# Spreading a row block's small VectorE operations over two steps, in a two-convolution and block-prediction kernel

**Profile.** One profiled execution on the slowest core, in us unless ns is written; L12 is line 12 of the kernel. 1 busy time (PEld: TensorE's weight loads), 2 busy tenths in 40 slices (PEclk: granted clock), 3 DMA queues, 4 the chain that ended last, 5 costly groups with the idle time before them and its releaser, 6 DMA issues. The chain is left out here.

```text
span 5051.6 us, 61251 instructions
## 1 busy us (share of the span) xinstructions
PE 4943.2 (98%) x21048; PEld 3978.0 (79%) x21048; DVE 4356.3 (86%) x3619; ACT 2630.0 (52%) x2481; POOL 2958.8 (59%) x1102
## 2 busy tenths in 40 slices
PE   8999999999999999899999999999999999999998
PEld 7787777878787877777788888888888888888886
DVE  6778888888889889999888888888888888888876
ACT  4455555555555555455555555555555555555553
POOL 3243444444444446677666666666666666666665
PEclk9999999999999999999999999999999999999999
DMA  4566665666666656666578888888888888888864
GB/s 129 159 179 176 182 174 150 160 152 162 158 161 159 161 150 166 158 178 175 167 232 261 250 260 262 260 257 253 262 259 254 260 259 255 261 254 256 260 175 130
DMA packets 675193, 1032.47 MB, mean 204 GB/s; under 512 B 206907, under 2 KB 272443, under 8 KB 674875
## 3 DMA queue, kind: packets, MB, share of 16 engines
q1 hardware_dynamic: 674034, 1028.41, 72.0%
q10 hardware_dynamic: 840, 0.07, 0.0%
HBM read 546.32 MB, written 403.88 MB: 188 GB/s over the span
## 5 line engine op out<-in xcount | busy, mean ns | idle before, releaser
L584 POOL TENSOR_TENSOR xl_a<-xt_a,xh_a 128x1024 fp32r<-128x1024 f32 x584 | 1463.7, 2506 | 1960.3 <-ACT xh_a L656 1952.7
L752 PE MATMUL P<-xh_a,w1hn 128*128 128x512 f32 x3456 | 1375.4, 398 | 76.1 <-ACT P L664 71.5
L940 DVE TENSOR_TENSOR diff_a<-yt_a 128x1024 f32<-128x1024 f32 x584 | 1374.9, 2354 | 62.7 <-DMA d_scratch<-diff_a 60.2
L752 PE MATMUL P<-hh_a,w2hn 128*128 128x512 f32 x3456 | 1369.3, 396 | 7.0 <-ACT P L673 3.8
L754 PE MATMUL P<-xl_a,w1hn 128*128 128x512 f32 x3456 | 1372.1, 397 | 0.0
L756 PE MATMUL P<-hh_a,w2ln 128*128 128x512 f32 x3456 | 1370.4, 397 | 0.0
L756 PE MATMUL P<-xh_a,w1ln 128*128 128x512 f32 x3456 | 1368.8, 396 | 0.0
L754 PE MATMUL P<-hl_a,w2hn 128*128 128x512 f32 x3456 | 1365.9, 395 | 0.0
L664 ACT ACTIVATE P<-P,bias,keep 128x1024 f32<-128x1024 f32 x576 | 677.6, 1176 | 1261.9 <-PE P L756 916.0
L594 POOL TENSOR_TENSOR ot_a<-yt_a,rt_a 128x1024 f32<-128x1024 f32 x365 | 1199.1, 3285 | 104.1 <-DVE yt_a L932 103.7
L673 ACT ACTIVATE P<-P,bias,keep 128x1024 f32<-128x1024 f32 x576 | 678.0, 1177 | 1074.1 <-PE P L756 1074.1
(11 more groups left out here) (118 smaller groups left out, 1690.4 us busy)
## 6 DMA issues: line engine op xcount, KB each, us to landing
xt_a<-in_x SPq DMA_DIRECT2D x1168, 192.0 KB, 3.3
out<-ot_a SPq DMA_DIRECT2D x730, 192.0 KB, 2.8
fy_a<-y_scratch SPq DMA_DIRECT2D x96, 1024.0 KB, 5.7
out<-fy_a SPq DMA_DIRECT2D x96, 1024.0 KB, 5.4
y_scratch<-yt_a SPq DMA_DIRECT2D x438, 192.0 KB, 2.7
xt_a<-in_x SPq DMA_DIRECT2D x1168, 64.0 KB, 3.1
rt_a<-rr_scratch SPq DMA_DIRECT2D x365, 192.0 KB, 3.4
hh_a<-hh_a SPq DMA_DIRECT2D x576, 66.0 KB, 2.4
```

The source lines that it names most:

```text
L584: nc.gpsimd.tensor_tensor(out=data(xl, s % 2), in0=xt[:, s % XR, :, :], in1=data(xh, s % 2).bitcast(F32), op=ALU.subtract).then_inc(x_spli ...
L752: nc.tensor.matmul(out, wh[:, k, :], high[:, slot, at:at + W], start=False, stop=False, skip_group_check=True)
L940: nc.vector.tensor_tensor(out=diff[:, d, :, :], in0=yt[:, i, :, 1:W + 1], in1=yt[:, i, :, 0:W], op=ALU.subtract).then_inc(y_diff, 1)
```

**Starting point.**

| | before |
|---|---|
| median of 3 runs | 5055.97 us |
| profiled execution, its own time | 5053.35 us |
| span of that execution | 5051.6 us |
| PE busy | 4943.2 us (98%) |
| VectorE busy | 4356.3 us (86%) |
| GpSimd busy | 2958.8 us (59%) |
| ScalarE busy | 2630.0 us (52%) |
| granted TensorE clock, mean | 0.993 |

**Computes.**

```python
y  = conv3x3(relu(conv3x3(x, w1) + b1), w2) + b2 + x
xl = y shifted right by one column, 0 in column 0
xc = y - xl
m  = abs(xc).max()                               # over all 16 images
lsb = 2 ** (round(log2(m / 2**7)) + 1)
q  = round(xc / lsb) * lsb
d  = 8x8 blocks of q, of image 0, for each channel   # 64 values each
a1, a2 = d of channels 0 and 1;  a = rows a1, a2, ones
p  = inv(a a^T) a d                              # identity if det(a a^T) is 0
r1 = quantized a^T p
rr = r1 where sum((d - r1)**2) <= 10 and the block isn't flat, else d
out = rr (as an image, the same for all 16) + xl
```

**Patch.** The small operations of a row block (`base_small`) become two functions: `base_spreads` (9 operations) stays at base stage 6, after the maximum; `base_inverse` (the rest) goes to base stage 13, and the store of the block's numbers from stage 7 to 14. `BASE_LEAD` goes from 12 to 19, `BLOCK_STEPS` from 31 to 30. The chunk coefficients (stage 5) move from `chunk_pairs`, ahead of `low`, to `chunk_sums`, at the end of VectorE's step. The load of a block's numbers moves from chunk stage 0 to stage 2. The scales from the guess are made at step `GUESS + LAG + 5`, after the maximum, in place of `GUESS + LAG + 3`, ahead of `low`. The ring of difference tiles has 3 places in place of 2.

```diff
-XR, HR, YR, OR, RR, DR = 7, 4, 3, 2, 3, 2
+XR, HR, YR, OR, RR, DR = 7, 4, 3, 2, 3, 3
...
-BASE0, BASE_LEAD = 16, 12
+BASE0, BASE_LEAD = 16, 19
 CHUNK0 = BASE0 + BASE_LEAD
-BLOCK_STEPS = 31
+BLOCK_STEPS = 30
...
-            if g == 0:
-                if k:
-                    sp.wait_ge(c_chosen, k)
-                of = p.stat_scr[j * 8:j * 8 + 8].rearrange("(a b) g k -> a b (g k)", a=1)
-                sp.dma_start(bs[:, :], of.broadcast_to([C, 8, W // GW * STATS * 4])).then_inc(s_in, 16)
+
+        def load_stats(j):
+            if j:
+                sp.wait_ge(c_chosen, j * NW)
+            of = p.stat_scr[j * 8:j * 8 + 8].rearrange("(a b) g k -> a b (g k)", a=1)
+            sp.dma_start(bs[:, :], of.broadcast_to([C, 8, W // GW * STATS * 4])).then_inc(s_in, 16)
...
-                if stage_of(BASE_AT, t, 7) is not None:
-                    store_stats(BASE_AT[t - 7])
+                if stage_of(BASE_AT, t, 14) is not None:
+                    store_stats(BASE_AT[t - 14])
...
+                if chunk_at(t, 2) is not None and chunk_at(t, 2) % NW == 0:
+                    load_stats(chunk_at(t, 2) // NW)
...
-        def base_small(j):
+        def base_spreads():
...
             tt(b, U, lb[:, 0, :], lb[:, 1, :], ALU.mult)
             stt(b, C12, U, -1.0 / 64, S12, ALU.mult, ALU.add)
+
+        def base_inverse():
...
             tt(b, U, CC[:, 0, :], CC[:, 1, :], ALU.mult)
             tt(b, V, C12, C12, ALU.mult)
...
         def chunk_pairs(t):
+            if chunk_at(t, 7) is not None:
+                k = chunk_at(t, 7)
+                dve.wait_ge(c_term1, k + 1)
+                tt(link, pix(cp[:, 0]), pix(cp[:, 0]), wide(C3), ALU.add)
+                dve.wait_ge(c_term2, k + 1)
+                tt(link, cp[:, 0, :, :], cp[:, 0, :, :], cp[:, 1, :, :], ALU.add)
+
+        def chunk_sums(t):
...
             if chunk_at(t, 5) is not None:
                 k = chunk_at(t, 5)
                 dve.wait_ge(s_in, 16 * (k // NW + 1))
...
                 chunk_pairs(t)
-                if flag is None and t == GUESS + LAG + 3:
-                    dve.wait_ge(guessed, 1)
-                    scales_of(p, nc, sc_link, sc, guess[:, 1:2])
-                    nc.vector.memset(part[:, 3:4], 0.0).then_inc(scaled, 1)
...
+                if flag is None and t == GUESS + LAG + 5:
+                    dve.wait_ge(guessed, 1)
+                    scales_of(p, nc, sc_link, sc, guess[:, 1:2])
+                    nc.vector.memset(part[:, 3:4], 0.0).then_inc(scaled, 1)
                 if stage_of(BASE_AT, t, 5) is not None:
                     base_sums(BASE_AT[t - 5])
                 if stage_of(BASE_AT, t, 6) is not None:
-                    base_small(BASE_AT[t - 6])
+                    base_spreads()
+                if stage_of(BASE_AT, t, 13) is not None:
+                    base_inverse()
                 chunk_sums(t)
```

More of the change, by code:

```diff
@@ L818, in base_sums @@
                 sums(base_link, SQ[:, i, :], pb[:, i])
-        def base_small(j):
+        def base_spreads():
             S11, S12 = tb[:, 0:2, :], tb[:, 2, :]
             HI, LO = tb[:, 4:6, :], tb[:, 6:8, :]
-            SS, C12, U, V, M, T, NM = tb[:, 8:10, :], tb[:, 10, :], tb[:, 11, :], tb[:, 12, :], tb[:, 13, :], tb[:, 14, :], tb[:, 15, :]
+            SS, C12, U = tb[:, 8:10, :], tb[:, 10, :], tb[:, 11, :]
             CC, F = tb[:, 16:18, :], tb[:, 18:20, :]
@@ L834, in base_small @@
             stt(b, C12, U, -1.0 / 64, S12, ALU.mult, ALU.add)
+        def base_inverse():
+            C12, U, V, M, T, NM = tb[:, 10, :], tb[:, 11, :], tb[:, 12, :], tb[:, 13, :], tb[:, 14, :], tb[:, 15, :]
+            CC = tb[:, 16:18, :]
+            b = base_link
             tt(b, U, CC[:, 0, :], CC[:, 1, :], ALU.mult)
@@ L873, in chunk_pairs @@
         def chunk_pairs(t):
+            if chunk_at(t, 7) is not None:
[5 more added lines that the diff above has]
+        def chunk_sums(t):
+            if chunk_at(t, 3) is not None:
+                k = chunk_at(t, 3)
+                dve.wait_ge(c_quant, k + 1)
+                sums(link, G3, cd[:, k % 2])
+            if chunk_at(t, 4) is not None:
+                k = chunk_at(t, 4)
+                for i in range(2):
+                    dve.wait_ge(c_prod, 2 * k + 1 + i)
+                    sums(link, G[:, i, :], cp[:, i])
             if chunk_at(t, 5) is not None:
@@ L890, in chunk_pairs @@
                 tt(link, C3, V, U, ALU.subtract)
[L891 to L907, removed]
             if chunk_at(t, 7) is not None:
```

**Outcome.** New time over old: 0.9896, so faster.

The median went from 5055.89 us (4 runs) to 5002.81 us (5000.08 to 5004.15, 4 runs): a ratio of 0.9896 with a 95% interval from 0.9883 to 0.9909, 53 us less. The profiled execution took 5000.08 us, its span is 4997.9 us.

What follows compares the result with a forecast made beforehand. TensorE was taken to bound the kernel. Stalls ended in blocks 1 to 6 (36 us), block 7 (2 us) and shortened small waits (2 us) sum to 40 us gained: 5016 us, range 5000 to 5040.

Steps and rivals of the forecast that it cites:

- six such stalls were worth 42 us: TensorE's matmul time lost in blocks 1 to 6: 18.6 us in blocks 1 and 2, 23.2 us in blocks 3 to 6.
- VectorE's backlog some 4 us lower: VectorE's backlog once a row block: its peak falls some 4 us, about what the stall is worth.
- the 36 us: Blocks 1 to 6: the gain expected from 42 us of stalls, with 1 us left in each block.
- some 9 us move seven steps later: VectorE's small operations: about 2 us stay at stage 6, some 9 us go seven steps later, behind no block sums.
- the 1 us of stall that was left in each of six blocks: TensorE in blocks 1 to 6: 1 us of stall expected to remain in each after the change.
- the third difference tile and the coefficients behind `low` give 2 us: Small waits: these two parts of the change shorten them, 2 us gained together.
- the moved guess gives nothing: Scales from the guess, made later: no gain, since GpSimd's reduction still holds up `xl`.
- block 7, where VectorE is saturated, gives 2 us: Block 7, VectorE busy 242.13 of 250 us: moving work gives little there, 2 us.
- The way to a slower kernel: Late coefficients delay GpSimd's `xl`; TensorE loses 1.5 us in 32 chunks, 48 us: 5064 us; slower overall had chance 0.05.

**Why the prediction was right.**

The main cause of the gain: in the kernel before, `base_small` ran into two or three GpSimd instructions in a row, and its operations waited for them. In the block looked at it took 11.3 us, of which 6.6 us were three operations on 4 elements that take 0.5 us alone. VectorE's `low` came late, the seed of the next first convolution behind it, and TensorE stood still for 4.2 us in a typical later block; the granted clock in the 8 us after that was 0.79, and the block cost some 6 us of matmul time (9.8 us in blocks 1 and 2: 42 of 109 matmuls). After the change the spreads, alone at the old step, take 1.8 us, the inverse falls between two GpSimd instructions and takes 3.9 us, and the stalls of blocks 1 to 6 are gone. Undoing the split alone brought 11.3 us and the stalls back and took 5034.7 us, 32 of the 53 us gained. With all of the operations whole in the new step they took 5.7 us, with no stall in blocks 2 to 6, and the kernel took 4994.8 us. It is the place, not the spreading. And with the split undone and GpSimd's two products moved one step later, TensorE's wait at the small operations was 0.4 to 0.5 us in each of blocks 1 to 6 in place of 4.2 to 4.3, with VectorE's program untouched: it is GpSimd that makes the place bad.

Point by point:

- That VectorE falls behind once a row block, that this delays the seed, and that six such stalls were worth 42 us: right. 48.6 us came back between 400 and 1875 us, that is the stalls and some 6 us more, most of it small waits around block 1.
- That two steps with a part of the work each keep VectorE's backlog some 4 us lower, the second of them behind no block sums: this was the forecast's reason why the stalls go, and it isn't the reason. Unspread, in the new step, the operations stalled nothing in blocks 2 to 6; with the block sums still ahead of them but GpSimd's products moved away, the stall there was all but gone too. The change put the larger half where GpSimd runs nothing for some 6 us, which the forecast didn't look for. That the time came out in the range is in this part luck: the 36 us were read from what the stalls cost, which any cure gives back.
- That about 2 us of the operations stay and some 9 us move seven steps later: the first is right (1.8 us), the second is the term that was mis-sized. The moved operations took 3.7 to 4.4 us in blocks 1 to 6. The forecast took the 11.3 us as the operations' own time, though the last two took 4.17 us where others took 0.16; the row itself asked for a look at GpSimd's timeline. So the 1 us of stall that was left in each of six blocks (6 us) wasn't there.
- That the third difference tile and the coefficients behind `low` give 2 us: too little. Two difference tiles in place of three, and nothing else, cost 12 us (5015.3 us; the one profiled execution, the fastest of four, shows 7 us of it in block 1): the wait for a store pushes the small operations back into GpSimd's instructions.
- That the moved guess gives nothing and that block 7, where VectorE is saturated, gives 2 us: near the forecast. TensorE's wait for `xl`, 10.7 us before, is 10.5 us after, and the stretch from 1875 to 2550 us gave 3.0 us. It might have given more: in block 7 both halves meet GpSimd, 19.4 us in all, where the operations whole take 12.6 us; with all of them in the new step that stretch gave 9.8 us.
- The way to a slower kernel, GpSimd late behind the late coefficients: not seen. TensorE waited no longer for `xl`, and no chunk between 750 and 1875 us cost any matmul time.

The sum, 40 us, was low by 13 us, mostly for two terms: the stall that was thought to be left, and the small waits that the third difference tile ended. The result, 5002.8 us, lies near the low end of the range.

What the runs didn't show: moving GpSimd's two products one step later, with VectorE's program as before, cut the small operations to 7.5 us and the wait there to 0.2 to 0.5 us in nearly every block, but made a new backlog behind the late products, and took 5045 us in both kernels where it was tried (the kernel before, and the kernel after with the split undone). So the waits are shown as the cause of the stall, but the gain was never had by taking them away alone. The split alone took 5026.1 us, 11 us more than the change with two difference tiles; the two differ in the coefficients, the later guess and the load of a block's numbers, and which of these it is wasn't tried. In the profiled executions of the two, 9.8 us more matmul time are missing from 400 to 750 us and 7.2 us more from 1875 to 2550 us. Nor was the stretch from 1875 us taken apart, where 41 us are still missing.

**What to carry to other kernels.**

When a small operation takes far longer than its size allows, set the two engines' timelines side by side: if it ends when an instruction of GpSimd ends, the time is a wait, and a step in which GpSimd is idle is worth more than fewer operations. Choose the place by where VectorE really is when its backlog is counted in, not by the step's number, and remove what makes it late (here a ring of two tiles) together with the move. Moving the other engine's work instead may only move the meeting, as it did in both tries here. And where GpSimd is busy some 70% of the time, as around block 7, splitting can mean meeting it twice.

**What the runs showed of the hardware.**

A chain of dependent small VectorE operations got one operation through for each GpSimd instruction in a run of them: three operations for `xl` and two products, 2.1 to 2.4 us each, in place of 0.16. It isn't only TENSOR_TENSOR: in block 1 with two difference tiles two SCALAR_TENSOR_TENSOR on 4 elements took 4.50 us and a TENSOR_SCALAR 2.06 us (0.36 and 0.23 us in the kernel after), while the TENSOR_REDUCE of the maxima kept their 1.2 us over the whole run.
